# Expert gate and up products computed transposed from staged weights, in an attention and mixture-of-experts kernel

**Profile.** How to read it: one execution, slowest core, us unless ns; L and a number is a source line. 1 busy time by engine, 2 the same in 40 slices (tenths; PEclk the granted TensorE clock), 3 DMA queues, 4 the chain that set the end, 5 groups by cost and what they waited for, 6 DMA issues and landing times.

```text
span 449.3 us, 6428 instructions
## 1 busy us (share of the span) xinstructions
PE 398.7 (89%) x1687; PEld 226.8 (50%) x1688; DVE 209.0 (47%) x514; ACT 187.0 (42%) x439; POOL 299.8 (67%) x323
## 2 busy tenths in 40 slices
PE   3998699799999998999999999999999999898810
PEld 1443245455455544566666666666656666444400
DVE  5878899798887741322322332232233223222200
ACT  4585036467676675333333333333333333233200
POOL 7989111059993571088888888888888888887530
PEclk9999659999999999999999999999999999999965
DMA  7399999989776798045445544544434544544136
GB/s 228 122 214 227 204 206 213 178 167 221 168 174 188 247 288 297 27 69 87 71 78 79 84 69 70 84 79 86 74 66 79 83 76 85 75 75 58 16 59 128
DMA packets 54186, 57.27 MB, mean 127 GB/s; under 512 B 11456, under 2 KB 49008, under 8 KB 53904
## 3 DMA queue, kind: packets, MB, share of 16 engines
q0 software_dynamic: 15440, 21.51, 28.2%
q1 hardware_dynamic: 25760, 22.83, 22.3%
q10 hardware_dynamic: 12960, 12.62, 10.8%
HBM read 37.40 MB, written 23.33 MB: 135 GB/s over the span
## 4 chain that ended last, share of the span: by engine, by line
PE 51%; DVE 13%; issue 11%; POOL 8%; DMA 7%; ACT 3%; SPq 2%; POOLq 0%; DVEq 0%
PE bank L843 19%; PE bank L859 10%; DVE pmax L1202 6%; PE bank L651 5%; PE bank L720 5%; PE bank L709 3%; POOL ks L573 3%; PE bank L833 2%; PE bank L851 2%; PE bank L748 2%; POOL out_dram L587 2%; DMA ks<-xn_d,get_row 2%; DMA odd_d<-late,slots 1%; POOL odd_d L587 1%; DMA out_dram<-late,slots 1%
## 5 line engine op out<-in xcount | busy, mean ns | idle before, releaser
L843 PE MATMUL bank<-wgu,late 128*128 x316 | 149.0, 594 | 1.1 <-ACT late L1076 1.1
L587 POOL DMA_INDIRECT out_dram<-late,slots x40 | 63.1, 1577 | 32.4 <-ACT late L1083 21.3
L859 PE MATMUL bank<-wdn,late 128*128 x316 | 81.5, 380 | 1.4 <-DVE late L1423 1.4
L1072 ACT ACTIVATE late<-bank 128x256 f32<-128x256 f32 x79 | 30.4, 384 | 122.9 <-PE bank L843 122.9
L996 ACT ACTIVATE pt<-bank 128x512 f32<-128x512 f32 x96 | 56.2, 599 | 50.5 <-PE bank L709 49.3
L843 PEld LDWEIGHTS bank<-wgu,late 128*128 128x128 f32 x316 | 53.9, 190 | 39.6 <-issue 39.6
L587 POOL DMA_INDIRECT odd_d<-late,slots x39 | 61.4, 1575 | 15.7 <-issue 8.9
L1202 DVE TRANSPOSE_TENSOR_REDUCE pmax<-bank 128x16 f32<-128x512 f32 x96 | 66.0, 703 | 12.8 <-PE bank L651 12.1
L859 PEld LDWEIGHTS bank<-wdn,late 128*128 128x128 f32 x316 | 53.9, 190 | 6.4 <-issue 2.4
L1416 DVE SCALAR_TENSOR_TENSOR late<-late,ks,bank 128x256 f32<-128x256 f32 x39 | 18.7, 481 | 71.0 <-ACT late L1072 71.0
L573 POOL DMA_INDIRECT ks<-xn_d,get_row x39 | 42.7, 1094 | 12.0 <-issue 8.8
(11 more groups left out here) (152 smaller groups left out, 496.1 us busy)
## 6 DMA issues: line engine op xcount, KB each, us to landing
qs_late<-q_d SPq DMA_DIRECT2D x40, 128.0 KB, 5.4
q_d<-early SPq DMA_DIRECT2D x16, 256.0 KB, 6.5
wgu<-in_L_ffn_w_gate_dram ACTq DMA_DIRECT2D x8, 512.0 KB, 4.7
wgu<-in_L_ffn_w_up_dram ACTq DMA_DIRECT2D x8, 512.0 KB, 6.6
wdn<-in_L_ffn_w_down_dram ACTq DMA_DIRECT2D x8, 512.0 KB, 6.1
qs_wgu<-q_d SPq DMA_DIRECT2D x24, 128.0 KB, 6.1
xs<-in_L_attn_x_dram SPq DMA_DIRECT2D x4, 512.0 KB, 3.9
xn_d<-early SPq DMA_DIRECT2D x4, 512.0 KB, 4.2
```

The source lines that it names most:

```text
L587: pool.indirect_dma_start(odd_d if j % 2 else out_rows, bass.IndirectOffsetOnAxis(ap=slots[:, j:j + 1], axis=0), ys[:, j % YRING, :], None ...
L843: mm = pe.matmul(bank[:, 2 + buf, :], xT[:, buf, c, :], wgu[:, bass.ds(e * KC + c, 1), :], start=(c == 0), stop=(c == KC - 1))
L859: mm = pe.matmul(bank[:, 4 + buf, 0:D], hT[:, buf, c, :], wdn[:, bass.ds(e * FC + c, 1), :], start=(c == 0), stop=(c == FC - 1))
```

**Old kernel.**

- time, median of 3 runs: 453.85 us (450.96 to 454.04)
- time of the profiled execution: 451.22 us
- its span: 449.3 us
- PE busy, whole span: 398.7 us (89%)
- POOL busy: 299.8 us (67%)
- DVE, ACT busy: 209.0 us, 187.0 us
- 190 to 240 us: PE, POOL, ACT, DVE busy: 50.00, 40.42, 17.06, 15.08 us
- 340 to 390 us: PE, POOL, ACT, DVE busy: 48.72, 40.84, 16.87, 14.49 us
- 390 to 430 us: PE, POOL busy; granted clock: 32.88, 28.66 us; 1.00
- ACT, one 128x512 f32 activation (L996): 599 ns
- ACT, one 128x256 f32 activation (L1072): 384 ns
- GpSimd, first send and last send start: 190.72 us, 429.60 us

**Reference program.**

```python
xn = _layernorm(x)                                   # x: (8, 256, 256)
x = x + attn(xn, Wqkv_w, Wqkv_b, out_w, out_b) + ffn(xn, w_router, w_gate, w_up, w_down)

# attn: 16 query heads of 16, one shared key/value head, causal softmax, output projection
# ffn, with xt = xn as 2048 rows of 256:
probs = softmax(einsum('td,ed->te', xt, w_router))   # 16 experts
top_w, top_e = top_k(probs, 4)
top_w = top_w / sum(abs(top_w))
for e in range(16):
    coeff = sum(where(top_e == e, top_w, 0.0))
    h = silu(xt @ w_gate[e]) * (xt @ w_up[e])        # 256 -> 256
    out = out + coeff[:, None] * (h @ w_down[e])     # 256 -> 256
```

**Modification.** Before tile j, ScalarE copies the whole gate and up block of its expert (128 x 1024 f32) to one of two fixed places, `wst`. TensorE takes 128x128 pieces of that copy as the stationary side and the transposed rows as the moving side, so that gate and up come out transposed (hidden index on partitions), in eight products of 128 columns in place of two of 512. The product gate times up is then already what down takes as its stationary side: the transposes of products, their copies and their semaphores go. The choice weight is now multiplied in by VectorE when it copies down's output to the send ring, which ScalarE did without a factor. Down of j-1 follows gate and up of j (before: j-2).

```diff
+        wst = late[:, 0:2 * KC * 2 * F].rearrange("p (b c f) -> p b c f", b=2, c=KC)
@@ GpSimd, gather(j)
                 if j >= RING:
-                    pool.wait_ge(h_ready, j - RING + 1)
+                    pool.wait_ge(y_ready, j - RING + 1)
@@ TensorE
-            def tile_gate_up(j, buf, e):
+            def tile_gate_up(j, buf):
                 pe.wait_ge(xgT_ready, j + 1)
-                for c in range(KC):
-                    mm = pe.matmul(bank[:, 2 + buf, :], xT[:, buf, c, :],
-                                   wgu[:, bass.ds(e * KC + c, 1), :], start=(c == 0), stop=(c == KC - 1))
+                pe.wait_ge(w_staged, j + 1)
+                for f in range(2 * FC):
+                    for c in range(KC):
+                        mm = pe.matmul(bank[:, 2 + buf, f * P:(f + 1) * P],
+                                       wst[:, buf, c, f * P:(f + 1) * P], xT[:, buf, c, :],
+                                       start=(c == 0), stop=(c == KC - 1))
                 mm.then_inc(gu_ps, 1)
-            def tile_hT(j, buf):
+            def tile_down(j, buf, e):
                 pe.wait_ge(h_ready, j + 1)
-                for c in range(FC):
-                    t = pe.transpose(bank[:, 6, c * P:(c + 1) * P], hh[:, buf, c * P:(c + 1) * P], ident[:, :])
-                t.then_inc(hT_ps, 1)
-            def tile_down(j, buf, e):
-                pe.wait_ge(hT_ready, j + 1)
...
                 for u in range(n):
                     j = base + u
-                    es[u] = expert(j)
-                    tile_gate_up(j, u % 2, es[u])
-                    if not (first and u < 2) and u < 2:
-                        es[u - 2] = expert(j - 2)
+                    if not (first and u == 0):
+                        e = expert(j - 1)
+                    tile_gate_up(j, u % 2)
                     if not (n == REST and u == n - 1):
                         tile_xT(j + 1, (u + 1) % RING, turn * 16 + (32 if u == RING - 1 else 16))
-                    if not (first and u < 2):
-                        tile_down(j - 2, u % 2, es[u - 2])
+                    if not (first and u == 0):
+                        tile_down(j - 1, (u + 1) % 2, e)
                     if first:
                         last_output(u)
-                    if not (first and u == 0):
-                        tile_hT(j - 1, (u + 1) % 2)
@@ ScalarE
+            def stage_weights(j, buf, last):
+                e = act.value_load(tile_e[0:1, bass.ds(j, 1)], min_val=0, max_val=E - 1)
+                if last is not None:
+                    act.wait_ge(gu_ps, last)
+                act.activation(wst[:, buf].rearrange("p c f -> p (c f)"),
+                               wgu[:, bass.ds(e * KC, KC), :].rearrange("p c f -> p (c f)"), ACT.Copy).then_inc(w_staged, 1)
-            def tile_y(j, r, sent):
-                act.wait_ge(dn_ps, j + 1)
-                if sent is not None:
-                    act.wait_ge(y_sent[r], sent)
-                act.activation(ys[:, r, :], bank[:, 4 + r % 2, 0:D], ACT.Copy).then_inc(y_ready, 1)
...
-                        tile_y(j - 2, r, None if first and u - 2 < YRING else turn * (RING // YRING * 16) + (u - 2) // YRING * 16)
+                    if not (n == REST and u >= n - 2):
+                        stage_weights(j + 2, u % 2, j + 1)
+            act.wait_ge(s_ps, B * NB)
+            act.wait_ge(experts_in, 16 * N_EXP)
+            act.wait_ge(tile_e_ready, 1)
+            stage_weights(0, 0, None)
             keep_context(B - 1, 1)
             tile_xT(0, 0)
+            stage_weights(1, 1, None)
             tiles(0, 0, True)
@@ VectorE
-            def tile_h(j, r):
-                buf = r % 2
+            def tile_h(j, buf):
+                dve.wait_ge(silu_ready, j + 1)
+                dve.tensor_tensor(hT[:, buf].rearrange("p c t -> p (c t)"), hh[:, buf, :], bank[:, 2 + buf, F:2 * F], ALU.mult
+                                  ).then_inc(h_ready, 1)
+            def tile_y(j, r, sent):
                 e = dve.value_load(tile_e[0:1, bass.ds(j, 1)], min_val=0, max_val=E - 1)
-                dve.wait_ge(silu_ready, j + 1)
-                dve.scalar_tensor_tensor(out=hh[:, buf, :], in0=hh[:, buf, :],
-                                         scalar=xg[r][:, bass.ds(e + D, 1)],
-                                         in1=bank[:, 2 + buf, F:2 * F], op0=ALU.mult, op1=ALU.mult
-                                         ).then_inc(h_ready, 1)
-            def tile_hT(j, buf):
-                dve.wait_ge(hT_ps, j + 1)
-                dve.tensor_copy(hT[:, buf].rearrange("p c t -> p (c t)"), bank[:, 6, 0:F]).then_inc(hT_ready, 1)
+                dve.wait_ge(dn_ps, j + 1)
+                if sent is not None:
+                    dve.wait_ge(y_sent[r % YRING], sent)
+                dve.tensor_scalar(ys[:, r % YRING, :], bank[:, 4 + r % 2, 0:D], xg[r][:, bass.ds(e + D, 1)], None, ALU.mult
+                                  ).then_inc(y_ready, 1)
```

More of the change, by code:

```diff
@@ L276, in attention_and_experts @@
         xgT_ready = sem("xgT_ready")
+        w_staged = sem("w_staged")
         gu_ps = sem("gu_ps")
@@ L279, in attention_and_experts @@
         h_ready = sem("h_ready")
-        hT_ps = sem("hT_ps")
-        hT_ready = sem("hT_ready")
         dn_ps = sem("dn_ps")
@@ L863, in tiles @@
             def tiles(base, turn, first, n=RING):
-                es = {}
                 for u in range(n):
                     j = base + u
-                    es[u] = expert(j)
-                    tile_gate_up(j, u % 2, es[u])
-                    if not (first and u < 2) and u < 2:
-                        es[u - 2] = expert(j - 2)
+                    if not (first and u == 0):
+                        e = expert(j - 1)
+                    tile_gate_up(j, u % 2)
                     if not (n == REST and u == n - 1):
                         tile_xT(j + 1, (u + 1) % RING, turn * 16 + (32 if u == RING - 1 else 16))
-                    if not (first and u < 2):
-                        tile_down(j - 2, u % 2, es[u - 2])
+                    if not (first and u == 0):
+                        tile_down(j - 1, (u + 1) % 2, e)
                     if first:
                         last_output(u)
-                    if not (first and u == 0):
-                        tile_hT(j - 1, (u + 1) % 2)
             def last_output(u):
@@ L895, in _ @@
             tiles(TURNS * RING, TURNS, False, REST)
[L896 to L901, removed]
+            tile_down(MT - 1, (MT - 1) % 2, expert(MT - 1))
         @block.scalar
@@ L1092, in tiles @@
                         keep_cxt(B - 1, 1)
-                    if not (first and u < 2):
-                        r = (u - 2) % YRING
-                        tile_y(j - 2, r, None if first and u - 2 < YRING else turn * (RING // YRING * 16) + (u - 2) // YRING * 16)
+                    if not (n == REST and u >= n - 2):
[4 more added lines that the diff above has]
+            stage_weights(0, 0, None)
             keep_context(B - 1, 1)
             tile_xT(0, 0)
+            stage_weights(1, 1, None)
             tiles(0, 0, True)
@@ L1102, in _ @@
             tiles(TURNS * RING, TURNS, False, REST)
-            for j in (MT - 2, MT - 1):
-                tile_y(j, j % YRING, 16 * (j // YRING))
         @block.vector
@@ L1410, in _, with tiles @@
             dve.wait_ge(tile_e_ready, 1)
-            def tile_h(j, r):
-                buf = r % 2
-                e = dve.value_load(tile_e[0:1, bass.ds(j, 1)], min_val=0, max_val=E - 1)
-                dve.wait_ge(silu_ready, j + 1)
-                dve.scalar_tensor_tensor(out=hh[:, buf, :], in0=hh[:, buf, :],
-                                         scalar=xg[r][:, bass.ds(e + D, 1)],
-                                         in1=bank[:, 2 + buf, F:2 * F], op0=ALU.mult, op1=ALU.mult
-                                         ).then_inc(h_ready, 1)
-            def tile_hT(j, buf):
-                dve.wait_ge(hT_ps, j + 1)
-                dve.tensor_copy(hT[:, buf].rearrange("p c t -> p (c t)"), bank[:, 6, 0:F]).then_inc(hT_ready, 1)
-            def tiles(base, first, n=RING):
+            def tile_h(j, buf):
[3 more added lines that the diff above has]
+            def tile_y(j, r, sent):
+                e = dve.value_load(tile_e[0:1, bass.ds(j, 1)], min_val=0, max_val=E - 1)
+                dve.wait_ge(dn_ps, j + 1)
[3 more added lines that the diff above has]
+                                  ).then_inc(y_ready, 1)
+            def tiles(base, turn, first, n=RING):
                 for u in range(n):
-                    tile_h(base + u, u)
+                    tile_h(base + u, u % 2)
                     if first:
@@ L1434, in tiles @@
                     if not (first and u == 0):
-                        tile_hT(base + u - 1, (u + 1) % 2)
-            tiles(0, True)
+                        sent = (u - 1) // YRING * 16
+                        tile_y(base + u - 1, (u - 1) % RING,
```

(8 more changed lines are left out.)

**Outcome.** Run time went down by 0.51%.

The changed kernel takes 450.29 us (median of 20 runs, 447.88 to 455.06), the kernel before 452.45 us (20 runs, 450.40 to 454.67). The ratio is 0.9949, 95% interval 0.9926 to 0.9973: 2.2 us faster by the medians, about 2.3 us by the ratio, within 1%. The ratio leaves out two of the 20 runs of the changed kernel (455.06 and 455.01 us), which fell in a slower state of the chip.

The account below looks back on a forecast made before the run. GpSimd, at 3.07 us a tile, would not get shorter, while TensorE's period would fall from 3.02 to about 2.80 us. Sum: 453.85 - 3.8 - 0.4 + 0.5, about 450 us; predicted 450.0 us, range 446 to 457.

Parts of the forecast that it names:

- The sum: Whole kernel: 453.85 - 3.8 - 0.4 + 0.5, about 450 us; chance of staying within 1% 0.41.
- GpSimd's waits before the odd sends: GpSimd's waits for outputs: what exceeds 0.30 us each can be won, 6.2 - 8 x 0.3 = 3.8 us.
- 0.4 us in the last sends: End of GpSimd's sends: a few tenths of a us more are won, entered in the sum as 0.4 us.
- The start: First send: first weight copy and earlier down product delay the attention output's store by up to 1 us; sum has 0.5.
- The term at the end: GpSimd's waits for outputs: 3.8 us won before odd sends, next to nothing before even ones, 0.4 us in the last sends.
- TensorE has no gaps: TensorE in the tile part: no idle time, period 3.02 us between pairs of product transposes, nearly level with GpSimd's 3.07 us.
- The weight loads: Gate and up on TensorE: sixteen loads at 0.11 us are 1.76 us, no more than the four matmuls' 1.88 us.
- The feared case: Gate and up: loads follow at their full 0.19 us, taking 3.04 us, period about 4.1 us, time about 535 us.
- ScalarE's copy: ScalarE's copy of weights before each tile: estimated at 1.03 us from its 256 and 512 wide operations, fitting its idle time.

**Why the prediction was right.**

**Main cause.** GpSimd holds both kernels. It spends 1.58 us on a send and 1.08 us on a gather, 0.3 us between them, 3.07 us a tile with six gathers to seven sends, and the change doesn't touch this. In neither kernel does it idle longer than 0.31 us at a time between the first send and the last few. TensorE's period fell from 3.02 to 2.87 us a tile, some 11 us over the tiles, but only 2.2 us of it reached the time (452.45 to 450.29 us, ratio 0.9949). With the gathers taken from GpSimd and given to SyncE as plain loads (the wrong rows, as much data), the changed kernel took 433.22 us and the kernel before 443.08 us, 9.9 us apart. So TensorE's gain is real, and GpSimd is what hides it.

**The sum.** The forecast was 450.0 us, from 3.8 us won on GpSimd's waits before the odd sends (those that add odd tiles to the second tensor), 0.4 us in the last sends, and 0.5 us lost at the start, on a measured 453.85 us. In the profiles the stretch from first to last send shrank from 238.88 to 236.39 us, so 2.5 us were won and not 4.2. The start, counted from the last score product to the first send, grew from 19.41 to 20.59 us, 1.2 us in place of 0.5. The net by these profiles is 1.3 us, by the medians 2.2 us, against the 3.7 us of the terms. That the time came out within 0.3 us was luck: the first three runs of the kernel before had a median of 453.85 us, 1.4 us above that of all twenty, and this made up for gains that were put too high. The mechanism and the direction were right; the terms were too favourable.

**The term at the end was mis-sized.** The prediction took 4.2 of the 5.0 us that GpSimd idles beyond 0.3 us each as recoverable, most of it as waits before odd sends, without asking where they lie. They all lie at the end: GpSimd of the kernel before never idles longer than 0.31 us from its first send until a wait that ends at 415.01 us. There 2.2 us stayed, nearly all between the last five sends: TensorE waits for gathers until the last one starts, at 418.53 us, and then hands over its last tiles at its own period, sends 2.98 and 2.86 us apart where GpSimd alone needs 1.9 us.

**"TensorE has no gaps" held only for part of the stretch.** It was read from a period near 302 us. TensorE of the kernel before was waiting for gathered rows from 387 us on, 5.8 us in all. The window from 340 to 390 us, with 48.72 us busy of 50, said so. The kernel before with its gathers made by SyncE was 9 us faster (443.08 against 452.17 us). The two engines were nearly level, but GpSimd was behind, with 3.07 us a tile against 3.02 us, and the sixteen places filled ahead hid it for some sixty tiles. In the changed kernel the lead shows sooner: the four places of the send ring fill, VectorE waits for a place in 49 of 79 tiles, and TensorE loses 6.3 us between 272 and 367 us, before its first wait for a gather. The prediction has nothing of this; it costs no time as long as GpSimd has work at hand.

**The weight loads came out as forecast.** From two loads 0.11 us apart the prediction put sixteen at 1.76 us, and they took 1.78 us with their matmuls. It compared them with 1.88 us for the four matmuls of before and so put their cost at nothing. But 1.88 us is those matmuls' recorded length; from their start to the next operation it was 1.72 us. Against this the loads cost 0.06 us a tile, so the period became 2.87 us and not 2.80. The feared case, loads one after another at their recorded 0.19 us and a time near 535 us, did not occur (its period of about 4.1 us follows from 1.72 us, while 1.88 us would make it 3.96 us): the recorded length of a load is not the distance between loads.

**The start.** The copy of the first expert's weights on ScalarE, 1.06 us, and an earlier down product stand ahead of the last attention output, whose store the first send awaits; the send starts 3.0 us after the store is issued in both kernels. With VectorE doing the first two copies and the output ahead of down, the way to the first send was 19.44 us, as before the change, but the time did not fall (450.41 us, ratio 0.9963, interval 0.9925 to 1.0001). That run makes both edits at once, so the 1.2 us aren't divided between copy and down product. The microsecond won at the start was not seen at the end. In that run's trace GpSimd lost 0.9 us to a wait for the send ring at 218 us, and 0.8 us more than the changed kernel before the last sends, behind a stretch of lower clock; whether other executions lose it there stays open.

**ScalarE's copy** was estimated at 1.03 us and took 1.06 us, in time that was idle. In the changed kernel with SyncE in place of GpSimd for the gathers, where TensorE has no slack, TensorE waited for ScalarE 1.7 us in all, and only at the start.

**What to carry to other kernels.**

Before shortening the busiest engine, add up an engine that runs in fixed small operations with its gaps: GpSimd was "busy" 82% of each window and yet full, since 0.3 us lay between any two of its operations. A ring filled ahead hides such an engine for a long stretch, so read the last third of a loop, not its middle, and look for the first wait on the ring. When such an engine also empties a ring, look for waits on that side too: they can pass through a third engine, as here through VectorE. To see what a gain on one engine is worth, take the load off the other one in both kernels and compare the four times. In the Trainium skill, "DMA: Bandwidth & Descriptors", section "SWDGE vs HWDGE vs iDMA", anything irregular or accumulating is to be issued from GpSimd; no run here tries the true gathers elsewhere, so the 433.22 us are a measure of the limit and not a version to use.

**What the runs showed of the hardware.**

Loads of 128x128 f32 pieces are recorded as 190 to 194 ns each, but sixteen of them alternating with matmuls of 128 columns took 1.78 us, 0.111 us a pair. With gathers by SyncE the tiles stayed 2.87 us apart from 192 to 405 us.

The granted clock fell after some of TensorE's waits for rows. Windows of the changed kernel, busy us (instructions) of PE, PEld, DVE, ACT, POOL, then granted clock, DMA share, GB/s:

```profile
380.00:390.00 10.00, 10.00 (x75) 9.27 (x74) 3.14 (x7) 6.04 (x12) 8.27 (x6) 1.00 0.47 79
390.00:400.00 10.00, 7.75 (x48) 7.08 (x47) 1.81 (x4) 3.67 (x7) 8.17 (x7) 0.83 0.52 72
```

```profile
393.99 0.44 PE L833 MATMUL bank<-ident,late 128*128 128x128 f32 x2 [2.25 <-DMA late<-xn_d,get_row]
394.26 1.84 PE L855 MATMUL bank<-wdn,late 128*128 x4
395.89 2.83 PE L845 MATMUL bank<-late 128*128 128x128 f32 x16
398.56 0.38 PE L833 MATMUL bank<-ident,late 128*128 128x128 f32 x2
```

After waiting 2.25 us, TensorE took 1.84 us for a down product that takes 1.03 us at the upper level of 2.4 GHz, and recovered within one tile; the mean of 0.83 lies between that level and the lower one of 1.2 GHz. The granted clock was 0.83 as well around a wait of 1.85 us in the same run (372.03 us) and around one of 2.22 us in the run with the shorter way to the first send. It stayed 1.00 around waits of 1.77 us in the changed kernel, of 1.82 and 1.73 us in that other run, and of 1.69 us, the longest, in the kernel before. The two drops at 372 and 394 us cost no time, since GpSimd idled nowhere longer than 0.31 us before 421 us.

The same 128x1024 f32 copy between places of SBUF took ScalarE 1.06 us and VectorE 0.69 us.
